# Two experts of eight chosen by maximum and first index, in shorter steps, with another order of the work on GpSimd

## The edit

The choice of two experts was a rank: each probability compared with each other of its token (4 x 8 x 8 elements a row). Now the maximum is taken, the first index that has it is marked, the marked one is lowered by 2, and the same is done once more. The count of picks is kept once a block, not once a tile, and three more matmuls on TensorE make up for it. The second copy of the rows and the token numbers are written by GpSimd. VectorE's steps are more and shorter and stand behind other units. On GpSimd the inverse root of a later block stands behind four of a block's eight scatters, not five; the scatters may start one unit earlier, and those of blocks 4 and 5 wait for progress of the weighted sums too. The tables at the end of a group of blocks are cut into eleven steps instead of seven, with the same work.

```diff
     "tensor": [steps({at(54, 1): [("TOT", 0)]},
                      [("T1", at(0, 1)), ("WO", at(1, 1)), ("T2", at(3, 1)), ("LG", at(4, 1)), ("PF", at(7, 1))], EARLY_BLOCKS),
                steps({21: [("TOT", 1)]}, [("T1", 1), ("WO", 2), ("T2", 6), ("LG", 7), ("PF", 13)], LATE_BLOCKS)],
-    "vector": [steps({at(54, 3): [("TA", 0)], at(54, 5): [("TB", 0)], at(54, 7): [("TC", 0)], at(55, 2): [("TD", 0)],
-                      at(55, 4): [("TE", 0)], at(55, 6): [("TF", 0)], at(56, 2): [("TG", 0)]},
-                     [("ADD", at(1, 3)), ("ST", at(1, 5)), ("AG", at(1, 7)), ("N1", at(2, 4)), ("N2", at(2, 6)),
-                      ("SH", at(4, 3)), ("RA", at(5, 0)), ("RB", at(5, 2)), ("RC", at(5, 4)), ("RD", at(5, 6)),
-                      ("RE", at(6, 0)), ("RF", at(6, 2)), ("CA", at(6, 4)), ("CB", at(6, 6)),
-                      ("IDX", at(7, 3)), ("INT", at(7, 5))], EARLY_BLOCKS),
-               steps({22: [("TA", 1), ("TB", 1)], 23: [("TC", 1), ("TD", 1)], 24: [("TE", 1), ("TF", 1)], 25: [("TG", 1)]},
-                     [("ADD", 3), ("ST", 3), ("AG", 3), ("N1", 5), ("N2", 5), ("SH", 8), ("RA", 9), ("RB", 9), ("RC", 10),
-                      ("RD", 10), ("RE", 11), ("RF", 11), ("CA", 12), ("CB", 12), ("IDX", 14), ("INT", 14)], LATE_BLOCKS)],
-    "scalar": [steps({}, [("CP1", at(0, 2)), ("CP2", at(3, 2)), ("EX", at(4, 5))], EARLY_BLOCKS),
+    "vector": [steps({at(54, 2): [("TA", 0)], at(54, 6): [("TB", 0)], at(55, 1): [("TC", 0)], at(55, 5): [("TD", 0)],
+                      at(55, 7): [("TE", 0)], at(56, 0): [("TF", 0)], at(56, 1): [("TG", 0)], at(56, 3): [("TH", 0)],
+                      at(56, 4): [("TI", 0)], at(56, 5): [("TJ", 0)], at(57, 0): [("TK", 0)]},
+                     [("ADD", at(1, 2)), ("S1", at(1, 4)), ("S2", at(2, 0)), ("AG", at(2, 1)), ("N1", at(2, 5)), ("N2", at(2, 7)),
+                      ("SH", at(4, 2)), ("R1", at(4, 7)), ("R2", at(5, 0)), ("R3", at(5, 1)), ("R4", at(5, 3)), ("R5", at(5, 5)),
+                      ("R6", at(5, 7)), ("R7", at(6, 2)), ("R8", at(6, 3)), ("R9", at(6, 4)), ("W1", at(6, 6)), ("W2", at(7, 0)),
+                      ("IDX", at(7, 2)), ("I2", at(7, 3)), ("INT", at(7, 4))], EARLY_BLOCKS),
+               steps({22: [("TA", 1), ("TB", 1), ("TC", 1)], 23: [("TD", 1), ("TE", 1)], 24: [("TF", 1), ("TG", 1)],
+                      25: [("TH", 1), ("TI", 1)], 26: [("TJ", 1), ("TK", 1)]},
+                     [("ADD", 3), ("S1", 3), ("S2", 3), ("AG", 3), ("N1", 5), ("N2", 5), ("SH", 8), ("R1", 9), ("R2", 9),
+                      ("R3", 10), ("R4", 10), ("R5", 10), ("R6", 11), ("R7", 11), ("R8", 12), ("R9", 12), ("W1", 12), ("W2", 12),
+                      ("IDX", 14), ("I2", 14), ("INT", 14)], LATE_BLOCKS)],
+    "scalar": [steps({}, [("CP1", at(0, 2)), ("CP2", at(3, 2)), ("EX", at(4, 3))], EARLY_BLOCKS),
                steps({}, [("CP1", 1), ("CP2", 6), ("EX", 8)], LATE_BLOCKS)],
     "gpsimd": [{}, steps({}, [("RS", 3)] + [(n, 15 + n) for n in range(2 * GT)], LATE_BLOCKS)],
 }
-EARLY_ROWS = [("RS", 0), ("RS", 1), *[(n, 0) for n in range(5)], ("RS", 2), *[(n, 0) for n in range(5, 8)],
-              *[(n, 1) for n in range(5)], ("RS", 3), *[(n, 1) for n in range(5, 8)],
-              *[(n, 2) for n in range(5)], ("RS", 4), *[(n, 2) for n in range(5, 8)],
-              *[(n, 3) for n in range(5)], ("RS", 5), *[(n, 3) for n in range(5, 8)],
-              *[(n, 4) for n in range(8)], *[(n, 5) for n in range(8)]]
+EARLY_ROWS = [("RS", 0), ("RS", 1)]
+for u in range(4):
+    EARLY_ROWS += [*[(n, u) for n in range(4)], ("RS", u + 2), *[(n, u) for n in range(4, 8)]]
+EARLY_ROWS += [(n, u) for u in (4, 5) for n in range(8)]
...
             def scatter_rows(u, n):
 
                 v = u % GU
+                if n == 0:
+                    second_copy(u)
                 pool.wait_ge(pre["indexed"], u + 1)
                 apart(pool)
                 to = bass.IndirectOffsetOnAxis(ap=index[:, v, n // GT, n % GT:n % GT + 1], axis=0)
@@ -590,6 +593,15 @@
 
             def inverse_rows(u):
                 inverse(pre["stats"], pre["rstd"], u, rtmp_r[:, u, :], mv_r[:, u, :, 1], rstd_r[:, u, :])
+
+            def second_copy(u):
+
+                pool.wait_ge(pre["normed"], u + 1)
+                apart(pool)
+                own.done(pool.tensor_scalar(rows[:, u % 2, 1, :, 0:D], rows[:, u % 2, 0, :, 0:D], 1.0, 0.0, ALU.mult, ALU.add))
+                for choice in range(2):
+                    own.done(pool.iota(rows[:, u % 2, choice, :, D].bitcast(I32), pattern=[[2 * P, GT]],
+                                       base=2 * P * GT * u + choice, channel_multiplier=2))
...
                 if kind == "RS":
                     inverse_rows(u)
                 else:
-                    pool.wait_ge(s[0]["max_done"], min(EARLY_BLOCKS[u] + at(7, 5) + 40 + 3 * (kind + 1), 32 * NQ))
+                    if u >= GU:
+                        pool.wait_ge(s[0]["pv_done"], LAYERS[0].G * (10 + u) + kind + 3)
+                    pool.wait_ge(s[0]["max_done"], min(EARLY_BLOCKS[u] + at(7, 4) + 40 + 3 * (kind + 1), 32 * NQ))
                     scatter_rows(u, kind)
...
                     elif kind == "PF":
                         v = u % GU
                         pe.wait_ge(pre["picked"], u + 1)
-                        pe.matmul(ps[:, second, 0:GT * E], tri[:, :], picked[:, v, :, :].rearrange("p t e -> p (t e)"),
-                                  start=True, stop=False)
+                        picks = picked[:, v, :, :].rearrange("p t e -> p (t e)")
+                        pe.matmul(ps[:, second, 0:GT * E], tri[:, :], picks, start=True, stop=False)
+                        for k in range(1, GT):
+                            pe.matmul(ps[:, second, k * E:GT * E], ones[:, :], picks[:, 0:(GT - k) * E],
+                                      start=False, stop=False, skip_group_check=True)
                         last = pe.matmul(ps[:, second, 0:GT * E], ones[:, :],
-                                         count[:, v, 0:GT, :].rearrange("p t e -> p (t e)"), start=False, stop=True)
+                                         count[:, v, :].unsqueeze(1).broadcast_to([P, GT, E]), start=False, stop=True)
                     else:
-                        last = pe.matmul(ps[:, second, 0:E], ones[:, :], count[:, GU - 1, GT, :], start=True, stop=True)
+                        last = pe.matmul(ps[:, second, 0:E], ones[:, :], count[:, GU, :], start=True, stop=True)
                     last.then_inc(pre["small"], 1)
...
-            def take_statistics(u):
-                for k in range(GT):
+            def take_statistics(u, half):
+                for k in range(2 * half, 2 * half + 2):
                     last = dve.bn_stats(stats[:, k, :], x[:, u * GT + k, :])
                 own.done(last)
...
-            def rank_experts(kind, u):
+            def choose(kind, u):
 
                 par, v = u % 2, u % GU
-                probs_e, ranks = exped[:, par, :, :], rank[:, v, :, :]
-                if kind == "RA":
+                ours = mine[:, par, :, :, :]
+                down_e = e_down[:, :].unsqueeze(1).broadcast_to([P, GT, E])
+                if kind == "R1":
                     dve.wait_ge(pre["exped"], u + 1)
-                    own.done(dve.tensor_reduce(r1[:, :], probs_e, AX, ALU.add))
+                    own.done(dve.tensor_reduce(r1[:, :], exped[:, par, :, :], AX, ALU.add))
                     own.done(dve.reciprocal(r2[:, :], r1[:, :]))
-                    own.done(dve.tensor_tensor(rc[:, :, :], probs_e, over_e(r2[:, :]), ALU.mult))
-                elif kind == "RB":
-                    mine = rc[:, :, :].unsqueeze(3).broadcast_to([P, GT, E, E])
-                    other = rc[:, :, :].unsqueeze(2).broadcast_to([P, GT, E, E])
-                    dve.tensor_tensor(cmp1, other, mine, ALU.is_gt)
-                    own.done(dve.tensor_tensor(cmp2, other, mine, ALU.is_equal))
-                elif kind == "RC":
-                    own.done(dve.tensor_tensor(cmp2, cmp2, lower[:, :, :].unsqueeze(1).broadcast_to([P, GT, E, E]), ALU.mult))
-                    own.done(dve.tensor_tensor(cmp1, cmp1, cmp2, ALU.add))
+                elif kind == "R2":
+                    own.done(dve.tensor_tensor(rc[:, :, :], exped[:, par, :, :], over_e(r2[:, :]), ALU.mult))
+                    own.done(dve.tensor_reduce(top[:, 0, :], rc[:, :, :], AX, ALU.max))
+                elif kind == "R3":
+                    own.done(dve.tensor_tensor(key[:, :, :], rc[:, :, :], over_e(top[:, 0, :]), ALU.is_equal))
+                    own.done(dve.tensor_tensor(key[:, :, :], key[:, :, :], down_e, ALU.mult))
+                elif kind == "R4":
+                    own.done(dve.tensor_reduce(key_max[:, :], key[:, :, :], AX, ALU.max))
+                    own.done(dve.tensor_tensor(ours[:, 0, :, :], key[:, :, :], over_e(key_max[:, :]), ALU.is_equal))
+                elif kind == "R5":
```

(116 more changed lines are left out.)

## The computation

```python
x = L0_attn_h                                              # 4 x 1024 x 128
x = x + _L0_attn_ref(_layernorm(x), Wqvk, Wo)              # causal, 16 heads of 8
# mixture of experts, on _layernorm(x)
scores = jnp.einsum('bted,de->bte', x, router_w)           # 8 experts
probs = softmax(scores)
routing_weights, routing_idx = jax.lax.top_k(probs, 2)
routing_weights = routing_weights / sum(routing_weights)
gate, up = ..., ...                                        # 128 -> 352
expert_out = (silu(gate) * up) @ down_proj                 # 352 -> 128
x = x + sum over the two experts of weight * expert_out
x = x + _L1_attn_ref(_layernorm(x), ...)                   # not causal, 16 heads, 4 for keys
x = x + _L1_ffn_ref(_layernorm(x), ...)                    # 128 -> 512 -> 128
```

## The kernel as it stood

| what | before |
|---|---|
| median of 3 runs | 1948.55 us (1944.9 to 1948.72) |
| the profiled execution: its time / its span | 1945.63 us / 1943.8 us |
| TensorE (PE) busy | 1744.0 us, 90% |
| VectorE (DVE) busy | 1384.8 us, 71% |
| ScalarE (ACT) busy | 1135.1 us, 58% |
| GpSimd (POOL) busy | 302.4 us, 16% |
| mean granted clock of TensorE | 0.938 |

### One profiled run, no edit

The page is one execution under the profiler, slowest core; times in us unless marked ns, Lnnn a source line. Parts: engine busy times, 40 slices in busy tenths (PEclk is TensorE's granted clock), DMA queues, the critical chain, the costliest instruction groups (busy, mean ns, idle before and its releaser), DMA issues.

```text
span 1943.8 us, 30690 instructions
## 1 busy us (share of the span) xinstructions
PE 1744.0 (90%) x10550; PEld 720.5 (37%) x10550; DVE 1384.8 (71%) x2395; ACT 1135.1 (58%) x2396; POOL 302.4 (16%) x385
## 2 busy tenths in 40 slices
PE   4599999998888788899868999999999999999887
PEld 2234444443343335565521222222222222222365
DVE  6577777787777616436489888888888888884386
ACT  3246666655454554233341777777777777777776
POOL 4100000001111203536350000000000000000255
PEclk9679999998888989899975999999999999999998
DMA  7644454432220001122142011111110111000000
GB/s 211 156 88 121 114 151 107 73 37 40 40 40 12 27 12 42 56 65 66 55 125 33 7 18 19 18 21 18 19 18 17 17 17 17 1 2 1 1 17 28
DMA packets 97575, 93.72 MB, mean 48 GB/s; under 512 B 47214, under 2 KB 75507, under 8 KB 95376
## 3 DMA queue, kind: packets, MB, share of 16 engines
q1 hardware_dynamic: 79872, 48.01, 15.0%
q0 software_dynamic: 9920, 37.87, 5.5%
q10 hardware_dynamic: 7632, 5.88, 1.1%
HBM read 48.03 MB, written 40.86 MB: 46 GB/s over the span
## 4 chain that ended last, share of the span: by engine, by line
PE 71%; DVE 13%; ACT 5%; issue 4%; POOL 3%; DMA 2%; ACTq 1%; another core or an unknown queue 1%; POOLq 0%; DVEq 0%; SPq 0%
PE ps L834 20%; PE ps L818 17%; PE ps L785 17%; DVE rowmax L1464 7%; PE ps L1011 2%; PE ps L991 2%; PE ps L983 2%; ACT probs L1204 2%; PE ps L850 2%; PE ps L1001 2%; DMA k_parts<-Q 2%; ACTq L1121 1%; PE ps L821 1%; PE ps L788 1%
## 5 line engine op out<-in xcount | busy, mean ns | idle before, releaser
L1464 DVE TENSOR_REDUCE rowmax<-ps 128x1 f32<-128x1024 f32 (+7 forms) x1024 | 973.5, 987 | 244.4 <-PE ps L785 122.4
L1204 ACT ACTIVATE probs<-ps 128x512 f32<-128x512 f32 (+3 forms) x1792 | 861.9, 555 | 392.9 <-PE ps L818 228.3
L785 PE MATMUL ps<-K,Q 72*128 72x512 bf16 (+3 forms) x1792 | 545.3, 379 | 62.7 <-DVE rowmax L1464 53.4
L818 PE MATMUL ps<-Q,K 75*128 75x512 bf16 (+3 forms) x1792 | 543.6, 365 | 11.9 <-ACT probs L1204 8.1
L834 PE MATMUL ps<-probs,V 128*9 128x512 f32 (+3 forms) x3584 | 443.6, 557 | 0.2 <-issue 0.2
L818 PEld LDWEIGHTS ps<-Q,K 75*128 75x128 bf16 x1792 | 167.3, 99 | 371.4 <-ACT probs L1204 260.5
L785 PEld LDWEIGHTS ps<-K,Q 72*128 72x128 bf16 x1792 | 151.9, 99 | 361.8 <-DVE rowmax L1464 204.3
L579 POOL TENSOR_SCALAR rtmp<-mv 128x4 f32<-128x4 f32 x8 | 1.9, 233 | 805.7 <-DVE mv L1383 805.7
L1714 DVE TENSOR_TENSOR Q<-ps,Q 128x352 f32<-128x352 f32 x78 | 40.9, 524 | 107.9 <-ACT Q L1251 83.7
L788 PE MATMUL ps<-causal,identb 128*128 128x128 bf16 x512 | 117.4, 232 | 0.0
L834 PEld LDWEIGHTS ps<-probs,V 128*9 128x9 f32 x3584 | 60.0, 89 | 145.6 <-ACT probs L1204 78.5
(11 more groups left out here) (223 smaller groups left out, 1429.6 us busy)
## 6 DMA issues: line engine op xcount, KB each, us to landing
dispatch<-wg POOLq DMA_DIRECT2D x16, 1170.0 KB, 9.0
Q<-q_parts SPq DMA_DIRECT2D x288, 64.0 KB
K<-k_parts SPq DMA_DIRECT2D x144, 64.0 KB
q_parts<-Q POOLq DMA_DIRECT2D x16, 384.0 KB, 3.6
Q<-dispatch SPq DMA_DIRECT2D x78, 65.0 KB
probs<-returned SPq DMA_DIRECT2D x8, 512.0 KB, 4.0
k_parts<-Q POOLq DMA_DIRECT2D x8, 384.0 KB, 7.1
V<-v SPq DMA_DIRECT2D x16, 144.0 KB
```

What stands on the lines that cost most here:

```text
L785: last = pe.matmul(buf[:, c:e], Q[0:CROSS, slot, j, i * P:(i + 1) * P], K[0:CROSS, slot, kj, c:e], start=True, stop=not diag)
L818: last = pe.matmul(ps[:, bank, c:HALF], K[0:KROWS, q, kj, t * P:(t + 1) * P], Q[0:KROWS, q, j, h * HALF + c:(h + 1) * HALF], start=True, s ...
L1204: act.activation(probs[:, (4 * m + j) % PR, c:HALF], ps[:, B_BANKS[(4 * m + j) % 3], c:HALF], ACT.Exp, scale=SCALE).then_inc(sl["exp_done" ...
L1464: dve.tensor_reduce(rowmax[:, par, 8 * j + i:8 * j + i + 1], score_a(i % 2)[:, 0:hd.keys(i)], AX, ALU.max).then_inc(sl["max_done"], 1)
```

## On the chip

The edit hardly moved the run time (-0.48%).

The changed kernel took 1937.41 us (median of 6 runs, 1933.1 to 1945.25) and the kernel before, on the same chip, 1944.26 us (1942.01 to 1948.72). The ratio is 0.9952, with a 95% interval of 0.993 to 0.9975: about 9 us faster by the ratio, while the two medians lie 6.9 us apart. The profiled execution took 1938.88 us with a span of 1937.0 us. Its total of VectorE's busy time fell from 1384.8 to 1371.4 us, TensorE's from 1744.0 to 1737.0 us, GpSimd's rose from 302.4 to 307.7 us, and the mean granted clock went from 0.938 to 0.943.

A forecast was written before the change was run, and what follows sets the result against it. VectorE's work between row maxima was taken to bound groups with routing, its time passing nearly one for one. Six early blocks give 11.7 us, smaller steps 2.5 us, the stall nothing: about 14 us, so 1934 us, between 1920 and 1948.

The forecast's parts named there:

- less work on VectorE: Routing in six early blocks: fewer passes and a copy moved to GpSimd save about 1.95 us a block, 11.7 us.
- shorter steps: VectorE's smaller steps behind short units should hide perhaps 0.4 us more a block, 2.5 us in all.
- the stall: VectorE's wait for the last scatter of the block two before, 3.18 us; expected to stay about 3 us.
- the two terms of its sum: Over the early blocks: 11.7 us from VectorE's reduced work and 2.5 us from smaller steps.
- nearly one for one to the end: In groups with a block: 15 us extra is about 11 us routing plus a stall, so VectorE time passes through.
- The strongest path to the other side: Four stalls lengthen by 3 us each, TensorE's clock falls, finer steps delay maxima: over 16 us together, 1952 us.

## Looking back

### Why the forecast came near the time, and by a wrong path

**The outcome and its cause.** The change made the kernel about 0.5% faster (0.9952, 0.993 to 0.9975). The cause is one wait on GpSimd: the eight scatters of block 5 now follow the weighted sums of the last attention group one by one. Before, they ran in a row at the border of the last two groups, and ScalarE stood for 8.99 us ahead of a copy of sums whose last matmul had ended, by its row, at 674.5 us. With that wait alone put into the kernel before, it took 0.9939 of its time (0.9918 to 0.996); with that wait alone taken out of the changed kernel, 0.9997 (0.9979 to 1.0016). The last group (from the split of the last row maxima of the layer to its last output) went from 45.56 to 34.97 us. Behind it the profile of the changed kernel is 3.4 us longer; why wasn't traced.

**The forecast** was 1934 us, 14 us faster than the 1948.55 us then known: 11.7 us from less work on VectorE, 2.5 us from shorter steps, nothing from the stall. The measured time, 1937.41 us, lies in its range, but by luck: the two terms of its sum, 14.2 us together, brought nothing in the groups in which they act (301.60 us before, 302.20 us after), and the pacing of the scatters, which stands in no term, made the whole gain. The diff and the profile of before held it. The chain of waits there has a row of 8.97 us with no known releaser in the very stretch in which eight scatters run in a row. The row, of the kernel before (start us, us, what):

```profile
674.03 8.97 another core or an unknown queue
```

It stands between ScalarE's last activation of a group and its copy of the outputs, which is why the time behind it could be had back at once.

**Less work on VectorE: right in size, wrong in worth.** The forecast took off 1.95 us a block. VectorE's busy time in a middle group fell from 33.24 to 31.48 us, 1.76 us. But "nearly one for one to the end" failed: the seven groups with routing in them took 301.60 us before and 302.20 us after. The ground for it was loose, too: it set a group with a block 15 us over one without, by 11 us of VectorE's work and a stall. Cut at the splits of the row maxima, a group without routing reads, in the kernel before:

```profile
302.92:335.20 32.28, 31.93 (x268) 14.40 (x267) 24.41 (x40) 21.15 (x52) 1.07 (x2) 1.00 0.50 117
```

So a middle group with a block (45.36 us, VectorE busy 33.24 us, clock 0.88) is 13.1 us longer for 8.8 us of work; the other 4.3 us hold the stall, 3.18 us in the block shown. The saving was spent on two other edits of the same change:

- *The wait ahead of the norm* (for the last scatter of the block two before). The forecast said that it stays at about 3 us a block, the earlier start of the scatters and the later norm against the later statistics and four scatters instead of three behind the inverse root. It grew, from 13.1 to 16.9 us over four blocks. With the statistics and the order on GpSimd put back together it was 6.9 us, so these two cost 10.0 us, and all the other edits gave 6.2; which of the two it was, no run tells.
- *The wait behind the norm.* The forecast didn't look at who reads the norm. Its second half now stands behind the last row maximum of a group and the split of all maxima, and TensorE, which turns the rows two units later, waited 6.2 us over six blocks where it had not waited before. Moved one unit forward, with the statistics and the order back as well, this wait vanished.

With all three taken back the seven groups took 289.38 us, 12.2 us less than before the change and 12.8 us less than after it, and the kernel 0.9884 of the time before (0.9862 to 0.9905). The step that failed was to price work and waits of one stretch separately and to call the waits unchanged. Whether VectorE's work is worth one for one once the new waits are gone stays open. In the first six of those groups 18.1 us went, more than VectorE's 9.0 us and the norm's wait (13.1 to 6.8 us) together; the seventh got 5.9 us longer, at a mean clock of 0.81 for 0.99, and why isn't shown. That the finer steps themselves hide 0.4 us a block was neither shown nor refuted.

**The clock behind a wait.** A wait at the norm can cost more than its length. In the changed kernel TensorE stood still from about 527 to 530.5 us, its granted clock fell from 1.00 to 0.50 (from 2.4 to 1.2 GHz) just after 530 us, and it was back at 1.00 soon after 537 us; the turn of the rows and a weighted sum ran at half speed in between (1.90 us for a sum that takes 1.04 us at full clock). The windows view of the changed kernel shows it (TensorE's busy time is the first number after the length, its clock the one ahead of the last two):

```profile
528.00:530.00 2.00, 0.00 (x0) 0.00 (x0) 1.22 (x3) 0.00 (x0) 0.00 (x0) 1.00 0.04 13
530.00:532.00 2.00, 0.40 (x3) 0.17 (x4) 1.90 (x5) 0.00 (x0) 0.00 (x0) 0.57 0.00 0
...
538.00:540.00 2.00, 1.92 (x22) 1.06 (x15) 1.20 (x5) 1.28 (x5) 0.00 (x0) 1.00 0.02 4
```

The page "TensorE: Matmul & The Clock Gate" of the Trainium skill says in "What's actually happening" that throttled is the default and activity releases it, with 1.2 and 2.4 GHz as the two levels; the trace agrees, with 0.50 and 1.00.

The kernel before ran at 0.50 at the same place, from 526 to 536 us, and its mean clock over the seven groups was 0.91, for 0.93 after the change. So a lower clock is not what ate the saving. The strongest path to the other side that the forecast named, four stalls longer by 3 us each with the lower clock in them, came true in direction only: they grew by 3.8 us in all, the mean clock did not fall, and the wait behind the norm stood in no path.

**What holds ScalarE up** is settled only in part. What came late is TensorE's signal. The copy waits for a semaphore that TensorE raises at the end of each weighted sum, and the trace records when it rises: in the layer's other sums at most 0.13 us after the row of the sum's last matmul ends, in the kernel before, 0.045 us in the median. At the border the last two steps came 4.9 and 8.5 us after it, the second at 683.00 us, 0.02 us ahead of the copy. In the changed kernel no step came later than 0.55 us. The longest was 9.0 us with the pacing taken out, 4.4 us with the eight scatters together later in the last group, away from the loads of the first expert tiles, and 2.6 us with the scatters at the border and the loads held back.

In the four kernels with such a row of scatters ScalarE's last long wait ended 1.1 to 1.7 us after GpSimd's last scatter. So the scatters do it wherever they run in a row, and the loads beside them make it worse: the last group took 40.3 us without the loads, 42.5 us with loads beside the end of the scatters, and 45.5 us with loads beside all of them (34.97 us with the pacing). By what way scatters hold up that signal stays open, and so does whether the matmul itself ended late, as the ends of matmuls are modelled. The loading of code is not it: from 675 to 684 us the queues that carry instructions moved no packet in the kernel before.

The loads suffer too: in the 9 us from 675 us SyncE issued five of them and their queue ran 583 packets in the kernel before; in the changed one it was seven, with 1094 packets. The page "DMA: Bandwidth & Descriptors" of the Trainium skill says in "Issuing engines are not separate DMA queues" that transfers of all issuing engines run on the same 16 engines and interleave; the trace agrees in that packets of both queues, 583 of loads and 199 of scatters, ran in these 9 us. But the 16 engines were busy for 31.5% of that time in the kernel before, so full DMA engines don't explain the wait of an activation that reads no transfer.

### What to carry to other kernels

When a trace is cut into groups by a recurring instruction and the groups are compared one by one, a gain shows where it is, and here it was in the one group in which VectorE does next to nothing; a wait with no named releaser in the chain of waits deserves a look before any count of instructions. Work moved off a busy engine pays only if the same edit doesn't lengthen a wait of that stretch: follow each moved step to its readers and to the buffers that it waits for. In this kernel, indirect scatters that nobody waits for soon were better spread over the work than issued in a row, by 0.6% of the time (0.9939, 0.9918 to 0.996).

### What the runs showed of the hardware that was not expected

Eight indirect scatters of 128 rows in a row (0.96 us each on GpSimd, 1.27 us apart) held up a signal between two engines that wait for none of them: TensorE's step of a semaphore, 0.045 us behind its matmul in the median, came 8.5 and 9.0 us behind it in the two profiles with tile loads beside the scatters, 4.4 and 2.6 us in two with the loads away or held back, and at most 0.55 us in the changed kernel, where the scatters came in ones and twos over 17 us. ScalarE, which waits for that signal, stood 9.0 and 9.5 us in the first two. GpSimd's copy of 512 elements a row took 0.62 us, against 0.42 us on VectorE, and is no step of the chain of waits in any kernel that has it.
